# Seven PSUM banks as one pool for all items, in place of a two-slot ring and banks of the experts' own

**Profiler page.** The page is one execution under the profiler, slowest core; times in us unless marked ns, Lnnn a source line. Parts: engine busy times, 40 slices in busy tenths (PEclk is TensorE's granted clock), DMA queues, the critical chain, the costliest instruction groups (busy, mean ns, idle before and its releaser), DMA issues.

```text
span 2070.8 us, 35338 instructions
## 1 busy us (share of the span) xinstructions
PE 1682.3 (81%) x13504; PEld 1212.3 (59%) x13588; DVE 1103.1 (53%) x2661; ACT 944.7 (46%) x1472; POOL 552.9 (27%) x598
## 2 busy tenths in 40 slices
PE   3676878765867888898989897889989859999987
PEld 2344656654645666566666555566767637666654
DVE  3665664465646655546464756544554633544354
ACT  3876555443556544243434332334445324454432
POOL 0015246334252321041111102512121271221122
PEclk8566898787878789798989896879999988999976
DMA  7002345333333221021212000132323223433311
GB/s 223 1 12 70 110 130 152 121 93 113 105 108 107 84 90 47 5 78 62 85 62 80 11 6 12 33 99 83 120 85 101 94 93 108 130 119 114 96 31 37
DMA packets 113542, 171.38 MB, mean 83 GB/s; under 512 B 13920, under 2 KB 85472, under 8 KB 113248
## 3 DMA queue, kind: packets, MB, share of 16 engines
q0 software_dynamic: 35072, 128.22, 19.7%
q1 hardware_dynamic: 78304, 40.90, 6.7%
HBM read 137.62 MB, written 31.46 MB: 82 GB/s over the span
## 4 chain that ended last, share of the span: by engine, by line
PE 50%; DVE 26%; issue 8%; ACT 6%; POOL 5%; DMA 4%; SPq 0%; DVEq 0%; POOLq 0%; ACTq 0%
PE ring L829 9%; PE pf L974 7%; PE ring L858 6%; PE py L890 6%; PE pd L985 6%; DVE probs L1470 4%; POOL sorted_x L719 3%; DVE mx L1478 3%; ACT probs L1062 2%; PE ring L803 2%; DMA wbuf<-in_we,widx 2%; DVE mx L1476 2%; PE ring L804 2%; PE ring L777 1%; PE pd L953 1%
## 5 line engine op out<-in xcount | busy, mean ns | idle before, releaser
L730 POOL DMA_INDIRECT wbuf<-in_we,widx x208 | 201.5, 969 | 754.4 <-DVE yo L1445 525.5
L1074 ACT ACTIVATE probs<-ring 128x1024 f32<-128x1024 f32 (+1 forms) x256 | 234.8, 918 | 346.2 <-PE ring L858 345.7
L974 PE MATMUL pf<-xsT,wbuf 128*128 128x128 f32 x1664 | 260.5, 307 | 51.4 <-DMA wbuf<-in_we,widx 27.6
L974 PEld LDWEIGHTS pf<-xsT,wbuf 128*128 128x128 f32 x1664 | 236.0, 217 | 75.1 <-issue 35.5
L858 PE MATMUL ring<-additive 128*128 128x256 bf16 (+2 forms) x940 | 241.4, 334 | 14.9 <-issue 14.9
L985 PE MATMUL pd<-wbuf,hT 128*128 128x128 f32 x1344 | 207.6, 297 | 32.8 <-DVE yo L1442 32.6
L1470 DVE SCALAR_TENSOR_TENSOR probs<-probs,ring 128x1024 f32<-128x1024 f32 x128 | 156.3, 1221 | 138.0 <-ACT probs L1062 136.4
L1117 ACT ACTIVATE hT<-pf,wbuf 128x128 f32<-128x128 f32 x512 | 146.3, 369 | 170.1 <-PE pf L974 169.8
L985 PEld LDWEIGHTS pd<-wbuf,hT 128*128 128x128 f32 x1344 | 185.3, 208 | 64.5 <-issue 62.6
L829 PE MATMUL ring<-qs,ks 32*128 32x256 f32 (+1 forms) x1536 | 185.0, 326 | 37.1 <-DVE probs L1470 18.7
L890 PE MATMUL py<-probs,vb 128*32 128x128 f32 (+1 forms) x3072 | 198.3, 384 | 0.5 <-ACT probs L1067 0.2
(11 more groups left out here) (213 smaller groups left out, 2557.0 us busy)
## 6 DMA issues: line engine op xcount, KB each, us to landing
xsb<-sorted_x SPq DMA_DIRECT2D x52, 256.0 KB
sorted_y<-yo SPq DMA_DIRECT2D x52, 256.0 KB, 2.3
sorted_x<-vcb SPq DMA_DIRECT2D x2, 2560.0 KB, 17.8
wbuf<-in_we,widx POOLq DMA_INDIRECT x208, 4.4
sorted_x<-xn,pos POOLq DMA_INDIRECT x160, 2.2
ybuf<-sorted_y,pos POOLq DMA_INDIRECT x160
out<-x SPq DMA_DIRECT2D x8, 256.0 KB, 3.0
probs<-in_sel SPq DMA_DIRECT2D x1, 1024.0 KB, 5.2
```

Of the source, the lines that this page charges most:

```text
L730: nc.gpsimd.indirect_dma_start(wbuf[:, slot, 0:n], None, t[f"we{l}"], bass.IndirectOffsetOnAxis(ap=widx[:, h, i:i + 1], axis=0)).then_inc( ...
L974: last = mm(pf[:, bank_of(item), c * P:(c + 1) * P], wbuf[:, n % NW, c * P:(c + 1) * P], xsT[:, s_, (i % QUAD) * P:(i % QUAD + 1) * P], st ...
L1074: release(go(probs[:, (TILE_P[item] - 1) % NB, :, 0:w], buf[:, :, 0:w], ACT.Exp, scale=SM))
```

**Old kernel.**

| | before |
|---|---|
| median of 3 runs | 2067.65 us |
| the profiled execution, its own time | 2072.64 us |
| its span in the trace | 2070.8 us |
| mean granted TensorE clock | 0.850 |
| VectorE busy | 1103.1 us (53%) |
| ScalarE busy | 944.7 us (46%) |
| GpSimd busy | 552.9 us (27%) |
| DMA traffic | 171.38 MB, mean 83 GB/s |

**Task.**

```python
x = L0_attn_x                                   # (16, 256, 128) f32
xn = _layernorm(x)
s = L0_attn(xn)            # 16 heads of 8: sin(30 * q.k / sqrt(8)) @ v
g = _silu(L0_ffn(xn))      # 8 experts, top 2, 128 -> 256 (gate, up) -> 128
x = x + s * g
xn = _layernorm(x)
s = L1_attn(xn)            # local groups of 32 tokens and clusters of 4
g = _silu(L1_ffn(xn))      # 8 experts, one for each token, 128 -> 512 -> 128
x = x + s * g
xn = _layernorm(x)
s = L2_attn(xn)            # gated scan over the tokens
g = _silu(L2_ffn(xn))      # dense, ternary weights, 128 -> 512 -> 128
x = x + s * g
xn = _layernorm(x)
s = L3_attn(xn)            # causal softmax attention
g = _silu(L3_ffn(xn))      # 8 experts, top 2, 128 -> 512 -> 128
return x + s * g
```

**Change tried.** All PSUM areas but `py` become one tensor `ring` of seven banks. A walk over the list gives each item its place ahead of time: a wide item (`sq`, `sk`, `sc`, `sin`, `max`, `aug`, `exp`) takes the pair (0,1), (2,3) or (4,5) whose later bank was given out first, any other item takes the one bank given out the longest ago; the sum of a dense group's `down` chunks keeps its bank until its last chunk. Each item waits for the items that held its banks before. `rk` writes both of its products to one bank. The number of expert tiles is no longer rounded up to a multiple of four: 39 in layers 0 and 3 and 23 in layer 1, 202 in all.

```diff
+FULL = [TOP[l] * HT + NE - 1 if TOP[l] else 0 for l in range(4)]
...
-        n = NTILES[l]
+        n = FULL[l]
         firsts += [(a + (b - a) * j / n, ("fu", l, h, j)) for j in range(n)]
...
+BANKS = 7
+FIRST_OF_TWO = (0, 2, 4)
+
+def wide(item):
+    return item[0] in ("sq", "sk", "sc", "sin", "max", "aug", "exp")
+
+def placed_in_banks():
+    given, holder, first_uses, found = [0] * BANKS, [None] * BANKS, [0] * BANKS, {}
+    for n, item in enumerate(PLAN):
+        if item[0] == "down" and item[3]:
+            if item[3] == CHUNKS - 1:
+                given[found["down", item[1], item[2], 0][0]] = n
+            continue
+        if item not in RING and item not in FIRST and item not in SECOND:
+            continue
+        if wide(item):
+            b = min(FIRST_OF_TWO, key=lambda b: (max(given[b], given[b + 1]), b))
+            mine = (b, b + 1)
+        else:
+            b = min(range(BANKS), key=lambda b: (given[b], -b))
+            mine = (b,)
+        assert max(given[m] for m in mine) < KEPT
+        first_uses[b] += 1
+        found[item] = (b, first_uses[b], sorted({holder[m] for m in mine if holder[m]}, key=lambda x: PLACES[x]))
+        for m in mine:
+            given[m], holder[m] = KEPT if item[0] == "down" else n + 1, item
+    return found
...
-        ring = ctx.enter_context(nc.psum_tensor("ring", [P, 2, 2, 512], F32))
-        pf = ctx.enter_context(nc.psum_tensor("pf", [P, 2, 512], F32))
-        pd = ctx.enter_context(nc.psum_tensor("pd", [P, TILES, D], F32))
+        ring = ctx.enter_context(nc.psum_tensor("ring", [P, BANKS, 512], F32))
         py = ctx.enter_context(nc.psum_tensor("py", [P, 512], F32))
...
-                if kind in IN_RING:
-                    slot = slot_of(item)
-                    buf = ring[:, slot]
-                    if use_of(item) > 1:
-                        pe.wait_ge(used[slot], use_of(item) - 1)
+                if item in PLACED:
+                    buf = banks(item)
+                    for x_ in PLACED[item][2]:
+                        pe.wait_ge(*used_at(x_))
...
-                    if bank_use(item) > 1:
-                        pe.wait_ge(f_used[bank_of(item)], bank_use(item) - 1)
                     for c in range(4):
-                        last = mm(pf[:, bank_of(item), c * P:(c + 1) * P], wbuf[:, n % NW, c * P:(c + 1) * P],
+                        last = mm(buf[:, 0, c * P:(c + 1) * P], wbuf[:, n % NW, c * P:(c + 1) * P],
                                   xsT[:, s_, (i % QUAD) * P:(i % QUAD + 1) * P], start=True, stop=True)
...
-                    pe.wait_ge(*bank_used_at(up))
-                    if SUMMED[item] > 1:
-                        pe.wait_ge(d_used, SUMMED[item] - 1)
+                    pe.wait_ge(*used_at(up))
...
-                        last = mm(pd[:, 0, :], hT[:, hidden(up), c * P:(c + 1) * P], wbuf[:, n, o + c * D:o + (c + 1) * D],
+                        last = mm(buf[:, 0, 0:D], hT[:, hidden(up), c * P:(c + 1) * P], wbuf[:, n, o + c * D:o + (c + 1) * D],
                                   start=c == 0, stop=c == chunks - 1)
```

More of the change, by code:

```diff
@@ L219, in second @@
         out.append((at, ({"fu": "fd", "up": "down"}[kind], l, h, j)))
-        if kind == "fu" and j % QUAD == QUAD - 1:
+        if kind == "fu" and (j % QUAD == QUAD - 1 or j == FULL[l] - 1):
             out.append((at, ("ys", l, h, j // QUAD)))
@@ L226, in experts @@
             second(min(t, open_[0][0] + 4 * UP_GAP) if open_[0][0] + 4 * UP_GAP < t else t)
-        n, q = (NTILES[l], j // QUAD) if kind == "fu" else (0, 0)
+        n, q = (FULL[l], j // QUAD) if kind == "fu" else (0, 0)
         if kind == "fu" and j == 0:
@@ L236, in experts @@
                 out.append((t, ("wl", l, h, j + NW - SECOND_LAG)))
-            if j % QUAD == 2 and q + 1 < n // QUAD:
+            if j % QUAD == 2 and QUAD * (q + 1) < n:
                 out.append((t + SECOND_GAP, ("tt", l, h, q + 1)))
-                if q + 2 < n // QUAD:
+                if QUAD * (q + 2) < n:
                     out.append((t + SECOND_GAP, ("xl", l, h, q + 2)))
@@ L315 @@
 SECOND = numbers(("down", "fd"))
-SUMMED = numbers(("down", "fd"), lambda x: x[0] == "fd" or x[3] == CHUNKS - 1)
 TILE_P = numbers(("sin", "exp"))
@@ L342, with last_of_quad @@
 QUAD_BEFORE, SECOND_BEFORE = {}, {}
+def last_of_quad(l, q):
+    return min(QUAD * q + QUAD, FULL[l]) - 1
 for n, (_, l_, h_, i_) in enumerate(QUAD_X):
@@ L345 @@
         _, lb, hb, ib = list(QUAD_X)[n - 2]
-        QUAD_BEFORE["tt", l_, h_, i_] = ("fu", lb, hb, QUAD * ib + QUAD - 1)
+        QUAD_BEFORE["tt", l_, h_, i_] = ("fu", lb, hb, last_of_quad(lb, ib))
 firsts = list(FIRST)
@@ L361, in passed @@
     return sum(x[0] == kind and also(x) for x in PLAN[:PLACES[item]])
+BANKS = 7
[23 more added lines that the diff above has]
+    return found
+KEPT = 10 ** 9
+PLACED = placed_in_banks()
 def slot_of(item):
-    return (RING[item] - 1) % 2
+    return PLACED[item][0]
 def use_of(item):
-    return (RING[item] - 1) // 2 + 1
-def bank_of(item):
-    return (FIRST[item] - 1) % 2
+    return PLACED[item][1]
 def hidden(item):
     return (FIRST[item] - 1) % HB
-def bank_use(item):
-    return (FIRST[item] - 1) // 2 + 1
 class Order:
@@ L549, in program @@
         ready = sem("ring_filled")
-        used = [sem(f"ring_slot{s}_used") for s in range(2)]
+        used = [sem(f"bank{s}_used") for s in range(BANKS)]
         f_ready = sem("first_product")
-        f_used = [sem(f"first_product_bank{s}_used") for s in range(2)]
         d_ready = sem("second_product")
-        d_used = sem("second_product_used")
         av_done = sem("values_summed")
@@ L602, in wait_filled, with banks @@
             eng.wait_ge(ready, RING[item])
+        def banks(item):
+            return ring[:, slot_of(item):slot_of(item) + (2 if wide(item) else 1), :]
         def used_at(item):
             return used[slot_of(item)], use_of(item)
-        def bank_used_at(item):
-            return f_used[bank_of(item)], bank_use(item)
         def quad_slot(table, item):
@@ L691, in _ @@
                     slot, use = quad_slot(QUAD_Y, item)
-                    sp.wait_ge(d_used, SUMMED["fd", l, h, QUAD * i + QUAD - 1])
+                    n = last_of_quad(l, i) % QUAD + 1
+                    sp.wait_ge(*used_at(("fd", l, h, QUAD * i + n - 1)))
                     rows = ys_d[h][i * QUAD * P:(i + 1) * QUAD * P, :].rearrange("(n p) d -> p n d", p=P)
@@ L726, in _ @@
                     if use > 1:
-                        pool.wait_ge(d_used, SUMMED[before["fd", slot]])
+                        pool.wait_ge(*used_at(before["fd", slot]))
                     before["fd", slot] = ("fd", l, h, i)
@@ L942, in _ @@
                         pe.wait_ge(gamma_sum, 2)
-                    if bank_use(item) > 1:
-                        pe.wait_ge(f_used[bank_of(item)], bank_use(item) - 1)
-                    mm(pf[:, bank_of(item), :], w12[:, i * P:(i + 1) * P], tokens_T(l, g),
+                    mm(buf[:, 0, :], w12[:, i * P:(i + 1) * P], tokens_T(l, g),
                        start=True, stop=True).then_inc(f_ready, 1)
@@ L948, in _ @@
                     up = ("up", l, g, i)
-                    pe.wait_ge(*bank_used_at(up))
-                    if i == 0:
-                        pe.wait_ge(d_used, SUMMED["down", l, g, CHUNKS - 1] - 1)
+                    pe.wait_ge(*used_at(up))
+                    buf = banks(("down", l, g, 0))
                     for j in range(TILES):
-                        last = mm(pd[:, j, :], hT[:, hidden(up), j * P:(j + 1) * P], w22[:, i, :], start=i == 0 and j == 0,
+                        last = mm(buf[:, 0, j * P:(j + 1) * P], hT[:, hidden(up), j * P:(j + 1) * P], w22[:, i, :], start=i == 0 and j == 0,
                                   stop=i == CHUNKS - 1, skip_group_check=True)
@@ L958, in _ @@
                     mm(buf[:, 0, 0:HT * NE], below[:, :], hsum[:, :, :].rearrange("p t e -> p (t e)"), start=True, stop=True)
-                    last = mm(buf[:, 1, 0:HT * NE], ones[:, :], hsum[:, :, :].rearrange("p t e -> p (t e)"), start=True, stop=True)
+                    last = mm(buf[:, 0, HT * NE:2 * HT * NE], ones[:, :], hsum[:, :, :].rearrange("p t e -> p (t e)"), start=True, stop=True)
                 elif kind == "tt":
@@ L1012, in _ @@
                 me.turn()
-                if kind in IN_RING:
-                    buf = ring[:, slot_of(item)]
+                if item in PLACED:
+                    buf = banks(item)
                 def release(ins):
@@ L1101, in _ @@
                     act.wait_ge(d_ready, SECOND[SECOND_BEFORE[item]])
-                    me.tell(go(hT[:, hidden(item), :], pf[:, bank_of(item), :], ACT.Relu, bias=b12[:, i:i + 1]),
-                            *bank_used_at(item))
+                    me.tell(go(hT[:, hidden(item), :], buf[:, 0, :], ACT.Relu, bias=b12[:, i:i + 1]),
+                            *used_at(item))
                 elif kind == "fu":
```

(23 more changed lines are left out.)

**Predicted.** The prediction took TensorE, with its items in one fixed order, to bound the kernel. Second products 30, ring 25 and tiles 12 sum to 67 us, so 2067.65 us becomes about 2000 us, range 1955 to 2050 us.

**Effect.** The kernel now needs 7.0% less time.

| | before | after |
|---|---|---|
| median | 2068.84 us (4 runs) | 1924.84 us (4 runs, 1920.28 to 1927.6) |
| ratio | 1 | 0.9297, 95% interval 0.9269 to 0.9324 |
| span of the profiled execution | 2070.8 us | 1925.7 us |
| mean granted TensorE clock | 0.850 | 0.863 |

The kernel is 144 us faster (7.0%). These are the busy times on the page after, which answer to the earlier trace rows: TensorE is busy 84.8 us less (1682.3 to 1597.5) and idle 60.3 us less (388.5 to 328.2). VectorE, with 1100.0 us after 1103.1, does the same work.

What follows compares the result with a forecast made beforehand.

Steps and rivals of the forecast that it cites:

- TensorE bounds the kernel, and a wait for a bank holds up what is behind it: Whole kernel: TensorE is busy 1682.3 of 2070.8 us, and in its fixed order a waiting item holds up everything behind it.
- 30 us from the second expert products' single bank: Second expert products: no longer needing the bank of the one just before, they win 30 of 32.6 us of waits.
- 25 us from the ring: Two-slot ring: short items no longer take two-bank slots, which wins 25 of 63.3 us of waits.
- three rows of waits, 63.3 us: TensorE's waits for two-slot ring banks that VectorE had not yet read out: 30.0, 18.7 and 14.6 us.
- Long items get about two slots again where experts run: Ring beside expert products: same seven banks, so about two slots for long items; up to three deep where few experts run.
- Six tiles, 12 us: Expert products: six of 208 tiles dropped at 2.25 us of TensorE each, 13.5 us, counted as 12.
- The wait for the sorted rows' DMA stays at 35.4 us: TensorE's wait for the DMA of sorted rows: claimed to stay at 35.4 us.
- part of the gain would turn into waits for data: Whole kernel: part of what is won turns into waits for data, against more bank waits in smaller rows; no size.
- Short items break up the pairs: Ring: long items reach back over fewer than two of their kind; ring waits double, 2089 us; slower by over 0.5%: 0.08.

**Why the direction was right and the size wrong.**

**The main cause.** The forecast was a gain of 67 us (30 from the second expert products, 25 from the ring, 12 from six tiles), and 144 us were measured: 2068.84 to 1924.84 us. With the old two-slot ring each item, even one that fills a single bank, took a two-bank slot, and the item two places later waited for its readout, with all of TensorE's fixed list behind it. Taking the short items out of the two slots, with the third pair still closed to long items, took a version with 202 tiles and the experts' banks pooled from 2048.57 to 1952.83 us, two thirds of the whole gain of 144 us. The step from there to the change, 28 us more (1924.84 us), is the third pair together with the free choice among all banks. Making long items wait again for the ring item two before them cost 79 us (2032.25 us), so the greater part was long items held up, not the short ones themselves.

**TensorE bounds the kernel, and a wait for a bank holds up what is behind it.** Right: with bank placement alone put back the time was 2051.12 us, though VectorE's work had stayed the same (1103.1 and 1100.0 us busy). The chain of work that ended last lay on TensorE for 50% of the span in both profiles, and on VectorE for 26% before and 21% after.

**30 us from the second expert products' single bank.** Wrong, as far as this step goes by itself. With the experts' three banks pooled and nothing else of the placement, the kernel took 2048.57 us, and 2051.12 us without the pooling, a difference within the intervals. The waits of second products for their one bank went (22.6 us with the old placement and 202 tiles, 32.6 us in the kernel before), but in their place the waits for weights grew from 44.4 to 52.6 us and those of first products for a bank from nothing to 8.4 us.

**25 us from the ring.** This is the term that failed most. The prediction named the cause, short items in two-bank slots, but priced it far too low. It was sized as a share of three rows of waits, 63.3 us; the steps that act on the ring brought 95.7 + 28.0 = 124 us. Two things were missing. First, those rows were a part: the waits that VectorE and ScalarE ended came to 263.2 us over all rows, in 250 stalls, and 97.6 us and 157 stalls of them went (some are waits for data and not for a bank). Second, a stall was priced by its idle time alone, while TensorE's busy time fell by 84.8 us, more than its idle time (60.3 us). About 45 us of that is the clock, as 90.4 us less of busy time lay at 1.2 GHz (482.0 us before, 391.6 after); the granted clock rose from 0.850 to 0.863. The tiles account for some 13 us. The other 27 us or so were not isolated. Fewer stalls may explain them: where TensorE doesn't stop, the records of neighbouring matmuls overlap by 0.07 to 0.16 us (one of 0.39 us begins at 1507.36 and the next at 1507.59), and 157 fewer stalls would be worth 11 to 25 us, an estimate from ends of matmuls that the profile models.

**Long items get about two slots again where experts run.** Right as a count of slots. Call depth the number of long items that come after the item whose readout a long item waits for, up to that long item itself; two slots with long items alone would give 2. Counted over the item list of the changed kernel it is 2.1 on average near expert products (one within four places), and 2.6 elsewhere. The word "again" was wrong. With the old placement it was 1.7, for short items took turns in the two slots, and with short items kept out of the two old slots it is 2.0; this small step brought 95.7 us, the short items' own freedom included. Seen over all items the reach changed more: long items that wait for the item two places before them fell from 447 to 30 of 776. The step that failed is thus the price of a reach that was too short, not the reach that the pool gives.

**Six tiles, 12 us.** Right within the noise: with the tiles put back the changed kernel took 1938.01 us, 13.2 us more (11 by the ratios, whose intervals just overlap).

**The wait for the sorted rows' DMA stays at 35.4 us.** Wrong: it grew to 57.1 us, and the waits for expert weights from 27.6 to 65.5. All waits that a DMA ended grew by 59.5 us, from 75.5 to 135.0. With the old placement and 202 tiles they were 97.6 us, so some 37 us of the growth came with the placement; each figure is from one execution. The prediction had said that part of the gain would turn into waits for data, but gave no size.

**Short items break up the pairs.** This rival was real but outweighed: with only two pairs, and short items let into them, the kernel took 1991.45 us, 38.6 us more than with them kept out, and still far under the 2051.12 us of the old placement. The third pair makes up for it (1924.84 us).

**What to carry to other kernels.**

Where one engine runs a fixed list, look at how many items each one reaches back for its buffer, not only at the total of the waits: a short item in a slot for long ones takes a turn from the long items behind it. Here the placement alone was worth about 124 us of 2069, from the same seven banks. When a change removes stalls of TensorE, price the matmuls behind them too, from the rows at either clock level, and look at the DMA waits next, for they can take back a part. Last, a wait that is long in the table need not be worth its length; pooling the experts' banks removed a row of 22.6 us and no time.

**What the runs showed of the hardware.**

Matmuls behind a stall ran slower where the clock fell: in the kernel before, behind a gap of 2.17 us, the clock fell at 1613.62 us; the key projection took 1.71 us and the second expert product 1.91 us, against 1.02 and 1.06 us at the upper level in the kernel after. The same happened in the kernel after behind a gap of 1.84 us: the clock fell at 1512.17 us, and a second product took 1.59 us.

In the profiled executions of the six experiments the granted clock was 0.849 to 0.854 with the three placements that kept the old wait (spans of 2029.8 to 2056.4 us) and 0.859 to 0.870 with the three that dropped it. Over all executions the two groups overlap (0.849 to 0.864, and 0.853 to 0.871), and the highest clocks were not those of the fastest kernel (0.863 to 0.866). The clock follows the placement in the mean, and isn't the whole of the gain.
